# A vision tower of convolution, two-way scan and experts: M built first and in two parts, other work re-ordered, five banks for the first tiles, and warming products

## The chip, the cores and the metric

The kernel runs as one program on the 8 cores of one Trainium2 chip. Each core takes one half (4 mirrored halves, 4 plain ones) of one of 4 images, and no core talks to another. The metric is the device time of the slowest core in microseconds (us). Engines: PE does the matrix products (PEld is its weight load), DVE, ACT and POOL do elementwise work and reductions, SP issues the transfers.

## The reference, cut to what matters

```python
h = tok(x)                  # 1x1 conv to 16 channels, batch norm, relu, 1x1 conv to 9 weights per pixel;
                            # out = sum over 3x3 neighbours of weight * pixel; seen as 4096 tokens of 64
h = concatenate([cls_tok, h])
h = h + s5(layernorm(h), fwd) + flip(s5(flip(layernorm(h)), bwd))
                            # s5: x_t = Lbar * x_(t-1) + B_bar u_t (complex, 64 states); y = gelu(Re(C x) + D u)
n = layernorm(h); H = gelu(n @ W1 + b1)            # 256 wide
p = softmax(H @ Wg + bg); e = argmax(p)            # 8 experts
h = h + p[e] * (H @ Wd[e] + bd[e])                 # only the best expert's output counts
```

## The kernel before, in words

Every order is written by hand: each engine has one list of instructions, and semaphores tie the lists together. The first half, `front`, makes the tokens. DVE multiplies the nine shifted pictures by their weights (`multiply`, line 367, tile `a_prod`, 512 columns each), in 4 chunks of 9, and PE turns and sums each product into a bank of PSUM (`add_up`, line 450, four products of 128 columns). A product of chunk n may overwrite its buffer once PE has summed the one of chunk n-1. Before chunk 0, `reduce` and `weigh(0..2)` make the weights, and DVE adds their bias (line 353). After chunk p-1 ACT takes its sums and squares (`moments(p)`, lines 593 and 598), POOL makes 1/sqrt by a power and one Newton step (`norm(p)`, lines 722 to 734), DVE scales (`scale(p)`, line 378), PE turns the result (`turn_out(p)`, line 465) and ACT keeps it as `u` (`keep_u(p)`, line 608). All these stand inside the lists of the chunks, so an engine that waits in one holds up what is written behind it.

Between the chunks the matrices of the scan are made. POOL makes `MP`, `MQ` and from them `M = MP - MQ` (line 780); PE turns M (`enter_matrices`, line 485; `carry_matrices`, 511; `hidden_matrices`, 519 and 520) and ACT copies the results out. POOL likewise makes `N` from `MP`, `MQ` of C (line 797), and PE makes from it `KI` (`token_matrices`, line 499). `enter_other` (line 532) applies the matrices to the half of the tokens that the core reads only for its end state. The expert matrix Wd is split in two parts: the high part is a rounded copy by ACT (line 671), the low part a subtraction by POOL (line 803).

The second half, `tokens_out`, runs the scan, then 17 tiles of experts (8 of item 0, 8 of item 1, one for the two end tokens). For a tile PE makes 6 products of 512 columns (`speak`, line 1164) into a bank of `pE`, DVE multiplies by the gate (`multiply`, line 1511, tile `b_ms`) and folds (`fold`, line 1522). In between PE, ACT and DVE prepare item 1: `turn_out(1)` on PE (line 1075), `high_u(1)` on ACT (line 1243), `low_u(1)` on DVE (line 1447), `hide(1, 0)` and `hide(1, 1)` on PE (line 1108), four activations on ACT for each, four `part` on DVE (line 1456), and `judge(1)` on PE (line 1121), from which item 1's gate comes. The banks of the three tiles in flight are `pE = (bank[6], bank[4], bank[5])`, and tile n waits until tile n-3 is multiplied; `hide(1, 0)` and `hide(1, 1)` write `bank[0:2]`. `low_u(1)` stands in DVE's list between the multiplication of tile 0 and that of tile 1.

## Time and profile before

| what | value |
|---|---|
| median of 3 runs | 134.22 us (134.04 to 134.24) |
| the profiled execution's own time | 134.02 us |
| its longest span, first to last instruction (cores 2 and 6) | 132.2 us |
| spans of the 8 cores | 129.8 to 132.2 us |
| mean granted TensorE clock of a core | 0.951 to 0.987 |
| PE busy, share of the span | 114.3 us, 86% |
| DVE busy, share of the span | 96.1 us, 73% |

The trace is of that one execution. Its own time is 1.8 us more than the longest span, and 0.2 us under the median. A granted clock of 1.00 is the full 2.4 GHz, 0.50 is 1.2 GHz. A line number is one of the kernel before unless the text says otherwise; "x8" counts instructions of the trace, where every product of 32-bit floats appears as two.

### The profile page before, as it was taken

Reading aid. Unit: us, or ns where it says so; the run is one execution under the profiler, and the core shown is the slowest. Engines: PE = TensorE matmul, PEld = TensorE weight load, DVE = VectorE, ACT = ScalarE, POOL = GpSimd, SP = SyncE. Lnnn points to the kernel's source line nnn. Section 1 sums busy time; section 2 is a strip of 40 time slices with the busy share of each in tenths; the row PEclk is TensorE's granted clock in tenths of the full one; section 3 lists DMA queues with packets and bytes.
Section 4 is the critical chain, followed back from the end, with each engine's and each line's share of the span. In section 5 each row is a group of like instructions: output and inputs, shape, how many; then the busy total and the mean of one; then the engine's idle time right before and its main releaser. Section 6 shows DMA issues by size and latency. Waiting matters only on the chain.

```text
span 132.2 us, 1926 instructions; the slowest of 8 cores (129.8 to 132.2 us)
## 1 busy us (share of the span) xinstructions
PE 114.3 (86%) x601; PEld 86.9 (66%) x601; DVE 96.1 (73%) x271; ACT 48.7 (37%) x177; POOL 58.9 (45%) x121
## 2 busy tenths in 40 slices
PE   5976999999699699989999879993999969799840
PEld 2414979889599567968878639782866628456430
DVE  1893999959759167997915379578089893979983
ACT  4615008939949923080033136100215712200000
POOL 2758407987498699500000500045402660171480
PEclk9999559999999999999999999999599999999996
DMA  5699961000000000000000000000000010010101
GB/s 43 113 362 315 335 189 36 7 0 0 0 0 5 0 0 0 0 0 0 5 0 0 0 0 0 2 0 0 0 5 0 0 40 0 0 42 5 40 0 42
DMA packets 2829, 5.24 MB, mean 40 GB/s; under 512 B 322, under 2 KB 1218, under 8 KB 2818
## 3 DMA queue, kind: packets, MB, share of 16 engines
q1 hardware_dynamic: 2818, 5.11, 13.7%
q8 instruction: 5, 0.08, 0.3%
q14 instruction: 6, 0.05, 0.1%
HBM read 4.59 MB, written 0.52 MB: 39 GB/s over the span
## 4 chain that ended last, share of the span: by engine, by line
PE 58%; DVE 15%; ACT 11%; DMA 6%; POOL 4%; issue 3%; SPq 1%; POOLq 0%; ACTq 0%
PE bank L1164 11%; PE bank L450 11%; DMA a_img<-in_image 6%; PE bank L1026 4%; ACT a_sq L598 4%; PE bank L532 3%; PE bank L433 3%; POOL b_guess L1611 3%; PE bank L1015 2%; PE bank L1121 2%; DVE b_stats L1418 2%; PE bank L1051 2%; DVE b_half L1522 2%; PE bank L1149 2%; PE bank L499 2%
## 5 line engine op out<-in xcount | busy, mean ns | idle before, releaser
L1164 PE MATMUL bank<-WdP,b_hid 128*128 128x512 f32 (+1 forms) x102 | 28.0, 417 | 0.0
L1164 PEld LDWEIGHTS bank<-WdP,b_hid 128*128 128x128 f32 (+1 forms) x102 | 18.4, 190 | 5.1 <-issue 0.8
L367 DVE TENSOR_TENSOR a_prod<-bank,a_odd 128x512 f32<-128x512 f32 x24 | 15.6, 678 | 0.0
L1609 POOL TENSOR_SCALAR b_var<-b_mv 128x8 f32<-128x8 f32 (+1 forms) x3 | 0.7, 234 | 31.9 <-DVE b_mv L1422 31.9
L1511 DVE TENSOR_TENSOR b_ms<-bank,b_gate 128x512 f32<-128x512 f32 (+1 forms) x17 | 11.6, 685 | 1.8 <-PE bank L1164 1.3
L982 POOL TENSOR_TENSOR b_quarter<-b_half 128x256 f32<-128x256 f32 (+1 forms) x8 | 5.9, 740 | 15.6 <-DVE b_half L1522 15.5
L417 PE MATMUL bank<-a_idle 128*128 128x256 f32 (+1 forms) x18 | 8.8, 639 | 1.6 <-DVE a_y L288 1.6
L450 PE MATMUL bank<-consts,a_prod 128*128 128x128 f32 x48 | 8.6, 328 | 0.0
L367 DVE TENSOR_TENSOR a_prod<-bank,a_even 128x512 f32<-128x512 f32 x12 | 8.2, 680 | 0.1
L1522 DVE TENSOR_TENSOR b_half<-b_ms 128x256 f32<-128x256 f32 (+1 forms) x17 | 8.1, 482 | 0.1
L450 PEld LDWEIGHTS bank<-consts,a_prod 128*128 128x128 f32 x48 | 7.5, 216 | 0.5 <-DVE a_prod L367 0.2
L1026 PE MATMUL bank<-b_Z,N 128*128 128x256 f32 x32 | 7.6, 381 | 0.0
L450 PE MATMUL bank<-a_later,a_prod 128*128 128x128 f32 x48 | 7.5, 309 | 0.0
L450 PE MATMUL bank<-a_earlier,a_prod 128*128 128x128 f32 x48 | 7.5, 289 | 0.0
L417 PEld LDWEIGHTS bank<-a_idle 128*128 128x128 f32 x18 | 4.1, 244 | 4.8 <-issue 3.0
L598 ACT ACTIVATE a_sq<-bank,a_total 128x64 f32<-128x64 f32 x24 | 7.2, 325 | 0.1
L450 PEld LDWEIGHTS bank<-a_earlier,a_prod 128*128 128x128 f32 x48 | 6.9, 207 | 0.4 <-issue 0.2
L450 PEld LDWEIGHTS bank<-a_later,a_prod 128*128 128x128 f32 x48 | 6.8, 211 | 0.4 <-issue 0.4
L1233 ACT ACTIVATE b_y<-bank 128x256 f32<-128x256 f32 x8 | 3.0, 386 | 10.8 <-PE bank L1026 10.8
L1456 DVE TENSOR_TENSOR b_hid<-b_whole,b_hid 128x512 fp32r<-128x512 f32 (+1 forms) x10 | 6.6, 668 | 0.2
L1026 PEld LDWEIGHTS bank<-b_Z,N 128*128 128x128 f32 x32 | 5.9, 190 | 1.2 <-issue 0.5
L724 POOL TENSOR_TENSOR a_guess<-a_var,minus_half 128x8 f32<-128x8 f32 (+1 forms) x4 | 5.7, 1422 | 0.3
(265 smaller groups left out, 253.0 us busy)
## 6 DMA issues: line engine op xcount, KB each, us to landing
a_odd<-in_odd SPq DMA_DIRECT2D x4, 264.0 KB, 9.7
a_img<-in_image SPq DMA_DIRECT2D x2, 512.0 KB, 7.7
a_even<-in_even SPq DMA_DIRECT2D x4, 256.0 KB, 9.1
ffn<-in_ffn SPq DMA_DIRECT2D x1, 648.0 KB, 9.0
tokens<-b_res SPq DMA_DIRECT2D x4, 128.0 KB
a_ssm<-in_ssm SPq DMA_DIRECT2D x1, 320.0 KB, 6.6
consts<-in_consts SPq DMA_DIRECT2D x1, 132.0 KB, 6.5
bias<-in_bias SPq DMA_DIRECT2D x1, 128.0 KB, 10.8
```

What stands on the lines that cost most here:

```text
L367: vec.tensor_tensor(prod[:, k], wdyn[:, k].unsqueeze(1).broadcast_to([128, CHANNELS, PAIRS]), there, ALU.mult).then_inc(filtered, 1)
L417: nc.tensor.matmul(pIdle[n][:, 0:columns], idle[:, 0:128], idle[:, 128:128 + columns], start=True, stop=True)
L433: last = nc.tensor.matmul(pWd[n][:, 0:3 * PAIRS].rearrange("p (m j) -> p m j", j=BLOCKS)[:, :, j], y[:, a:a + 128], w2, start=(j == 0), st ...
L450: last = nc.tensor.matmul(pS[n][:, 128 * b:128 * b + 128], part, moved, is_transpose=True, start=(k == 0 and b == 0), stop=(k == TAPS - 1 ...
L598: last = nc.scalar.activation(sq[:, t, :], pS[p - 1][:, F * t:F * t + F], ACT.Square, scale=-float(F), bias=total[p % 2][:, t:t + 1], accu ...
L724: gp.tensor_tensor(y_, x, g.minus_half[0:P, 0:T], ALU.pow).then_inc(newton, 1)
L982: nc.gpsimd.tensor_tensor(to[0:P, 0:T], a[:, :, 0], a[:, :, 1], ALU.add).then_inc(adding, 1)
L1026: last = nc.tensor.matmul(pY[2 * d + r][:, q], g.N[:, n, d, slot:slot + 2, :], before(Z[n], d)[:, q], start=False, stop=(n == 1), skip_gro ...
L1164: last = nc.tensor.matmul(pE[n % NE][0:P], hid[i][value][:, h, t % 2, 128 * (t // 2):128 * (t // 2) + P], WdP[weight][:, h, :], start=(k = ...
L1456: vec.tensor_tensor(hid[i][1][:, h, par, c], whole[:, h, par, c], hid[i][0][:, h, par, c], ALU.subtract).then_inc(parted, 1)
L1511: vec.tensor_tensor(ms[n % 2][0:P].rearrange("p (e f) -> p e f", e=EX), pE[n % NE][0:P].rearrange("p (e f) -> p e f", e=EX), gate[i][0:P, ...
L1522: vec.tensor_tensor(half[k % 2][0:P, t % 2], a[:, 0], a[:, 1], ALU.add).then_inc(folded, 1)
```

## The change

It has seven parts.

1. M is kept as its two summands, `M[0]` and `M[1]` (with the sign in the coefficient), and made on POOL ahead of `norm(0)` and `norm(1)`. Each product of PE on M becomes two. The two halves of `enter_matrices` have a bank each and stand after (1, 2) and (1, 4) of the chunks, `hidden_matrices` after (1, 6), `turn_out(0)` after (2, 0), and chunk 2 waits for both copies of ACT, as it uses one of the banks.
2. `fine_angles` moves on DVE from chunk 0 to before it, ACT's rounding of them ahead of its first wait; `scale(0)` goes from (1, 1) to (1, 6).
3. `weigh(2)` moves behind the second sum of chunk 0. One more warming product of 512 columns stands before `reduce`, one before `weigh`, and one of 256 columns behind each of the first seven sums of chunk 0. The three of 256 columns ahead of the last `turn_out` are gone.
4. `enter_other(True, ...)` moves from chunk 2 into chunk 3, `enter_other(False, ...)` from chunk 3 to behind it.
5. N is made in two pieces, the first ahead of `norm(3)`, the second behind `last_normed`; `token_matrices` and ACT's copies are split likewise, and `enter_back(0)` and `enter_forward(0)` come before `within(FWD, 1)`.
6. The low part of Wd is made on POOL after the third `stated` of the scan, its high part on ACT after the copies of KI; DVE's low part of W1 and the parts of Wg move behind `states(FWD, 0)`.
7. `pE` has five banks, the two new ones `bank[0]` and `bank[1]`. `hide(1, 0)` moves behind tile 4 and waits until five tiles are multiplied; `turn_gate(0)`, `turn_out(1)` and `add_bias(0)` move behind tile 4, and DVE's `part(1, 0, ...)` behind tile 5. The order of transfers starts with `ident` ahead of the rows of chunk 0.

```diff
-        M = sb("M", [128, 2, SLOTS, F])
+        M = [sb(f"Mpart{m}", [128, 2, SLOTS, F]) for m in range(2)]
...
+        pLV = (g.bank[5], g.bank[2])
+        pToken = (g.bank[5], g.bank[6])
...
             def enter_matrices(quarter):
...
                 for n, (d, slot) in enumerate(pairs):
-                    last = nc.tensor.matmul(pM[:, 128 * n:128 * n + 128], M[:, d, slot:slot + 2, :], g.turn if quarter else g.ident,
-                                            start=(n == 0), stop=(n == 3), skip_group_check=True)
+                    for m in range(2):
+                        last = nc.tensor.matmul(pLV[quarter][:, 128 * n:128 * n + 128], M[m][:, d, slot:slot + 2, :],
+                                                g.turn if quarter else g.ident, start=(n + m == 0), stop=(n == 3 and m == 1),
+                                                skip_group_check=True)
...
-            keep_warm(4, CH, 0)
+            keep_warm(5, CH, 0)
             for n in range(4):
                 reduce(n)
+            keep_warm(1, CH, 0)
             pe.wait_ge(idle_made, 2)
-            for n in range(3):
+            for n in range(2):
                 weigh(n)
+            pe.wait_ge(ident_in, 16)
             for n in range(CHUNKS):
                 for k in range(TAPS):
                     add_up(n, k)
-                    if (n, k) == (0, 3):
+                    if n == 0 and k < 7:
+                        keep_warm(1, 256, n)
+                    if (n, k) == (0, 1):
+                        weigh(2)
+                    if (n, k) == (0, 7):
                         turn_in_ends()
                     if (n, k) == (1, 2):
+                        enter_matrices(0)
+                    if (n, k) == (1, 4):
+                        enter_matrices(1)
+                    if (n, k) == (1, 6):
+                        hidden_matrices()
+                    if (n, k) == (2, 0):
                         turn_out(0)
...
-                    if (n, k) in ((2, 6), (2, 7)):
-                        enter_other(True, k - 6)
...
+                    if (n, k) in ((3, 4), (3, 5)):
+                        enter_other(True, k - 4)
+            for t in range(2):
+                enter_other(False, t)
+            enter_end(nc, g, OTHER).then_inc(g.entered_other, 1)
             turn_out(CHUNKS - 1)
...
-    pE = (bank[6], bank[4], bank[5])
+    pE = (bank[6], bank[4], bank[5], bank[0], bank[1])
+    def speech(n):
+        return pE[n if n < 5 else (n - 5) % NE]
...
         def hide(i, h):
             if h == 0:
                 pe.wait_ge(u_made, i)
+            if i == 1 and h == 0:
+                pe.wait_ge(chosen, 5)
...
-            if n >= NE:
-                pe.wait_ge(chosen, n - NE + 1)
+            if n >= 5:
+                pe.wait_ge(chosen, n - 5 + 1 if n < 8 else n - NE + 1)
...
-            if i == 0 and t == 3:
-                turn_out(1)
-            if i == 0 and t == 4:
+            if i == 0 and t == 5:
                 hide(1, 0)
...
-            if i == 0 and t == 2:
+            if i == 0 and t == 4:
                 turn_gate(0)
-            if i == 0 and t == 3:
+                turn_out(1)
                 add_bias(0)
...
             if i == 0 and t == 3:
-                part(1, 0, 0)
                 scale(2)
             if i == 0 and t == 4:
-                part(1, 0, 1)
                 base(0)
             if i == 0 and t == 5:
+                part(1, 0, 0)
+                part(1, 0, 1)
                 low_u(2)
...
+        pool.wait_ge(stated, 3)
+        pool.wait_ge(g.wd_high, 1)
+        gp.tensor_tensor(g.WdP[1][:], g.Wd, g.WdP[0][:], ALU.subtract)
```

The first place is PE's list from tile 2 to `hide(1, 0)`. In the kernel before (a product writes `bank`; `b_gate` is the gate that is turned, `b_xn` the tokens of `turn_out(1)`, `bias` the `add_bias(0)`, `b_u` the input of `hide`, and a tile of experts is a row and its "x5"):

```order
L1164 MATMUL bank<-WdP,b_hid 128x512 [waits b_parted]
L1164 MATMUL bank<-WdP,b_hid 128x512 x5
L1139 MATMUL bank<-consts,b_gate 64x128 [waits b_dv]
L1075 MATMUL bank<-consts,b_xn 128x128 [waits b_normed]
L1075 MATMUL bank<-consts,b_xn 128x128 x3
L1164 MATMUL bank<-WdP,b_hid 128x512 [waits b_parted,b_chosen]
L1164 MATMUL bank<-WdP,b_hid 128x512 x5
L1149 MATMUL bank<-bias,b_gT 128x512 [waits b_u_made,b_gate_kept]
L1108 MATMUL bank<-b_u,W1P 128x512 [waits b_activated,b_u_made]
```

The same place in the changed kernel, from tile 3 on:

```order
L1172 MATMUL bank<-WdP,b_hid 128x512 [waits b_parted]
L1172 MATMUL bank<-WdP,b_hid 128x512 x5
L1172 MATMUL bank<-WdP,b_hid 128x512 [waits b_parted]
L1172 MATMUL bank<-WdP,b_hid 128x512 x5
L1146 MATMUL bank<-consts,b_gate 64x128 [waits b_dv]
L1080 MATMUL bank<-consts,b_xn 128x128 [waits b_normed]
L1080 MATMUL bank<-consts,b_xn 128x128 x3
L1157 MATMUL bank<-bias,b_gT 128x512 [waits b_u_made,a_bias_in,b_gate_kept]
L1115 MATMUL bank<-b_u,W1P 128x512 [waits b_activated,b_chosen,b_u_made]
```

Tiles 3 and 4 now stand ahead of the turning of `b_xn`, and the first product of `hide(1, 0)` has a wait for `b_chosen`, which counts DVE's multiplications. On DVE nothing moved there; in the changed kernel its list reads as follows from tile 0 to tile 2 (`b_stats`, `b_mv` belong to the end tokens, `b_u` is `low_u(1)`):

```order
L1517 TENSOR_TENSOR b_ms<-bank,b_gate 128x512 [waits b_dv,b_spoke]
L1424 BN_STATS b_stats<-bank 2x6 [waits b_turned_in]
L1428 BN_AGGR b_mv<-b_stats 2x2 [waits b_counted]
L1453 TENSOR_TENSOR b_u<-bank,b_u 128x512 [waits b_u_high]
L1517 TENSOR_TENSOR b_ms<-bank,b_gate 128x512 [waits b_spoke]
L1528 TENSOR_TENSOR b_half<-b_ms 128x256 [waits b_chosen]
L1517 TENSOR_TENSOR b_ms<-bank,b_gate 128x512 [waits b_folded,b_spoke]
```

`low_u(1)` still comes before the multiplications of tiles 1 to 4. The third place is PE's list of the first chunk; in the changed kernel it begins so (`a_y` is `weigh`, `a_prod` a product of DVE, `a_idle` a warming product):

```order
L425 MATMUL bank<-small,a_y 128x24 [waits a_relued]
L425 MATMUL bank<-small,a_y 128x24 x3
L442 MATMUL bank<-consts,a_prod 128x128 [waits a_filtered,a_ident_in]
L442 MATMUL bank<-consts,a_prod 128x128 x3
L409 MATMUL bank<-a_idle 128x256
L442 MATMUL bank<-consts,a_prod 128x128 [waits a_filtered]
L442 MATMUL bank<-consts,a_prod 128x128 x3
L409 MATMUL bank<-a_idle 128x256
L425 MATMUL bank<-small,a_y 128x24 [waits a_relued]
L425 MATMUL bank<-small,a_y 128x24 x3
```

Before, all three `weigh` stood ahead of the first sum, and the sums of the chunk followed each other with nothing between them.

## Rows read from the trace of the kernel before

**Rows 1.** The page's part on the chain that ended last, by engine.

```profile
PE 58%; DVE 15%; ACT 11%; DMA 6%; POOL 4%; issue 3%; SPq 1%; POOLq 0%; ACTq 0%
```

**Rows 2.** Spans and granted clock of two cores.

```profile
core 0: 130.3 us, clock 0.987
core 2: 132.2 us, clock 0.951
```

**Rows 3.** Chain of core 2: start us, us, what; parts do not overlap.

```profile
11.79 3.69 PE bank L433 x24
...
27.39 0.89 PE bank L485 x8
28.28 0.48 PE bank L450 x4
...
30.39 1.62 ACT a_sq L593 x16
32.04 2.48 ACT a_sq L598 x16
```

**Rows 4.** Timeline of DVE, core 2: start us, us, instructions, [idle before, releaser].

```profile
13.30 0.69 DVE L367 TENSOR_TENSOR a_prod<-bank,a_even 128x512 f32<-128x512 f32 x1
...
37.77 0.69 DVE L378 TENSOR_TENSOR a_xn<-bank,a_factor 128x512 f32<-128x512 f32 x1 [2.23 <-POOL a_factor L734]
...
47.28 1.15 DVE L401 BATCH_NORM_STATS2 a_last_stats<-bank 128x6 f32<-128x64 f32 x8 [3.70 <-PE bank L450]
```

**Rows 5.** Timeline of POOL, core 2, chunks 2 and 3.

```profile
34.68 0.20 POOL L722 TENSOR_SCALAR a_var<-a_var 128x8 f32<-128x8 f32 x1 [2.31 <-ACT a_sq L598]
...
37.53 0.20 POOL L734 TENSOR_TENSOR a_factor<-a_guess,a_corr 128x8 f32<-128x8 f32 x1
37.69 2.33 POOL L689 TENSOR_TENSOR a_MP<-a_ssm,a_Pc 128x1280 f32<-128x1280 f32 x1
...
46.95 3.03 POOL L797 TENSOR_TENSOR N<-a_MP,a_MQ 128x640 f32<-128x640 f32 x2
```

**Rows 6.** Windows of core 2: stretch, length, PE, PEld, DVE, ACT, POOL busy, PEclk, DMA.

```profile
13.60:20.30 6.70, 6.70 (x32) 5.94 (x32) 6.60 (x13) 0.78 (x5) 1.33 (x8) 0.50 0.78 254
92.50:95.50 3.00, 3.00 (x11) 2.47 (x10) 0.00 (x0) 0.36 (x2) 1.50 (x6) 0.51 0.00 0
```

**Rows 7.** Chain of core 2 from the last chunk to the scan.

```profile
50.39 0.87 PE bank L417 x4
...
56.06 0.59 ACT KI L676
...
62.66 0.86 PE bank L1015 x4
```

**Rows 8.** Timeline of core 2, all engines, at 52 us.

```profile
52.31 2.35 POOL L803 TENSOR_TENSOR WdP<-ffn,WdP 128x1024 fp32r<-128x1024 f32 x1
52.38 2.30 DVE L1398 TENSOR_TENSOR corr_last<-guess_last 128x8 f32<-128x8 f32 x1 [0.94 <-POOL guess_last L801]
```

**Rows 9.** Timeline of core 0, tiles of item 0, several engines.

```profile
91.12 0.21 PE L1043 MATMUL bank<-consts,small 64*2 64x64 f32 x1 [2.10 <-POOL small L1631]
91.27 1.65 PE L1164 MATMUL bank<-WdP,b_hid 128*128 128x512 f32 x6
...
94.12 0.69 DVE L1447 TENSOR_TENSOR b_u<-bank,b_u 128x512 fp32r<-128x512 f32 x1 [2.16 <-ACT b_u L1243]
94.73 0.68 DVE L1511 TENSOR_TENSOR b_ms<-bank,b_gate 128x512 f32<-128x512 f32 x1
...
96.97 0.69 DVE L1511 TENSOR_TENSOR b_ms<-bank,b_gate 128x512 f32<-128x512 f32 x1
...
99.74 0.96 PE L1108 MATMUL bank<-b_u,W1P 64*128 64x512 f32 x6
...
103.04 0.15 ACT L1243 CAST b_u<-bank 64x2 fp32r<-64x2 f32 x1
...
104.98 2.25 PE L1121 MATMUL bank<-b_hid,WgP 128*16 128x512 f32 x8 [1.33 <-DVE b_hid L1456]
```

More of the change, by code:

```diff
@@ L332, in vector @@
             link(last)
-            def fine_angles():
-                for d in range(2):
-                    last = vec.scalar_tensor_tensor(out=part_turn[:, d, :], in0=steps4[:], scalar=fine[:, 1, d:d + 1],
-                                                    in1=ang[:, d, :], op0=ALU.mult, op1=ALU.add)
-                last.then_inc(whole_turn, 1)
+            for d in range(2):
+                last = vec.scalar_tensor_tensor(out=part_turn[:, d, :], in0=steps4[:], scalar=fine[:, 1, d:d + 1],
+                                                in1=ang[:, d, :], op0=ALU.mult, op1=ALU.add)
+            last.then_inc(whole_turn, 1)
             def centre_b():
@@ L495, in token_matrices @@
                 for (d, which), slots in first.items():
[L496 removed]
+                    if d != way:
+                        continue
+                    n = which
                     for par in range(2):
                         slot = slots[par]
[L499 removed]
+                        last = nc.tensor.matmul(pToken[d][:, 128 * n:128 * n + 128], M0[:, d, 1 - par:3 - par, :],
                                                 N[:, 0, d, slot:slot + 2, :], start=(n == 0 and par == 0),
[L501 removed]
+                                                stop=(which == 1 and par == 1), skip_group_check=True)
                     if which == 0:
[L503 removed]
+                        nc.tensor.matmul(pToken[d][:, 128 * n:128 * n + 128], g.center, diag[:, d, :], start=False, stop=False,
                                          skip_group_check=True)
@@ L510, in carry_matrices @@
                 for n, (d, slot, to) in enumerate(ends):
-                    last = nc.tensor.matmul(pM[0:F, 128 * n:128 * n + 128], M[:, d, slot, :], to,
-                                            start=(n == 0), stop=(n == 3), skip_group_check=True)
+                    for m in range(2):
+                        last = nc.tensor.matmul(pM[0:F, 128 * n:128 * n + 128], M[m][:, d, slot, :], to,
+                                                start=(n + m == 0), stop=(n == 3 and m == 1), skip_group_check=True)
                 last.then_inc(w_out, 1)
@@ L517, in hidden_matrices @@
                 pe.wait_ge(m_made, 1)
-                pe.wait_ge(ffn_in, 32)
+                pe.wait_ge(ffn_in, 16)
                 nc.tensor.matmul(pHid[:, 0:HID], g.center, g.ffn[:, FFN["W1"]], start=True, stop=False, skip_group_check=True)
-                nc.tensor.matmul(pHid[0:F, HID:HID + 128], M[:, FWD, 4, :], g.ident, start=False, stop=True,
-                                 skip_group_check=True).then_inc(g.first_made, 1)
+                for m in range(2):
+                    last = nc.tensor.matmul(pHid[0:F, HID:HID + 128], M[m][:, FWD, 4, :], g.ident, start=False, stop=(m == 1),
+                                            skip_group_check=True)
+                last.then_inc(g.first_made, 1)
             def enter_other(far, t):
@@ L579, in tensor @@
             enter_own_first()
-            token_matrices()
+            token_matrices(FWD)
             turn_out_last()
+            token_matrices(BWD)
         def scalar(act):
```

124 lines of the change are left out of this document (52 added, 72 removed).

## The prediction, made before the changed kernel was run

> **What bounds the kernel now.** I read the chain that ended last first: PE stands for 58% of it, DVE for 15%, ACT for 11% [rows 1], so no engine is the bound everywhere and each stretch must be asked for the wait that ends last. The cores come second: core 0 needs 130.3 us at a mean clock of 0.987, core 2 132.2 us at 0.951 [rows 2]. The windows show two stretches of core 2 at half the clock, one in chunk 0 and one in the tiles of item 0 [rows 6]. Then the timelines. In chunk 0 DVE never stops: its first product ends at 13.30 + 0.69 = 13.99 [rows 4], and it is busy for 6.60 of 6.70 us while PE runs at half the clock [rows 6]. That half clock hides behind DVE. In chunks 2 and 3 the round trip of the layer norm ends last: ACT takes sums and squares (1.62 + 2.48 = 4.1 us [rows 3]), POOL needs 37.53 + 0.20 - 34.68 = 3.05 us for the factor [rows 5], and DVE waits for it, 2.23 us before `scale(2)` [rows 4]. From 50 us on PE works nearly without a stop up to the tiles. There, on core 0, PE waits 2.10 us for the end token at 91.12, and from then to `judge(1)` at 104.98, 13.86 us [rows 9], DVE sets the pace: `low_u(1)` at 94.12, and from then on multiplications with their folds at (96.97 - 94.73) / 2 = 1.12 us each [rows 9], then four `part`.
>
> **The change, part by part.** I walk core 2 to the tiles and core 0 through them.
>
> *Chunk 0.* The first sum can start at 13.99 instead of 15.49, when the three `weigh` of 3.69 us ended [rows 3]. PE then has 9 sums of 0.48 [rows 3], seven warming products of 0.87 / 2 = 0.435 [rows 7], one `weigh` (between 3.69 / 3 = 1.23 [rows 3], partly at half clock, and half of that; I take 0.8) and a small product of 0.2 (2 x 0.11, from 0.89 for 8 [rows 3]): 4.32 + 3.05 + 0.8 + 0.2 = 8.4, so the chunk ends at 22.4. DVE without `fine_angles` would have allowed an earlier end; the warming products use up the gain. Chunk 0 becomes bound by PE.
>
> *Chunk 1.* 9 sums 4.32; `enter_matrices` is 32 instructions on two summands where it was 16, so 4 x 0.89 = 3.56 [rows 3]; `hidden_matrices` 0.435 + 0.44 = 0.87. Together 8.75: chunk 1 ends at 31.15. ACT may start the moments of chunk 1 only behind `keep_u(0)`, which waits for `turn_out(0)`, now behind (2, 0): 31.15 + 0.48 + 0.15, and 0.2 for the copy, is 32.0. Before, they started at 30.4 [rows 3]. That M is ready 3 to 5 us sooner brings nothing here; its products, twice as many, are what is late. The factor comes at 32.0 + 4.2 + 0.1 + 3.05 = 39.4 and `scale(2)` starts at 39.5 instead of 37.77 [rows 4], 1.7 us later.
>
> *Chunk 3.* The product after `scale(2)` is there at 39.5 + 0.6 + 0.6 = 40.7. PE then has 8 sums 3.84, `turn_out(2)` 0.45 and two `enter_other` of 0.87 (four instructions of 256 columns, as [rows 7]): 6.03, end 46.7. Before it was 47.28 [rows 4]; this is where the 1.7 us come back, as the waiting `enter_other(False)` is out of the chunk. DVE's statistics end 1.75 later, at 48.5. POOL is later still: 39.4 + 2 x 2.35 for `MP`, `MQ` + 3.03 / 2 for the first N + 3.05 for `norm(3)` [rows 5] = 48.7, because N now stands ahead of the norm. `scale(3)` starts at 48.75, `turn_out(3)` at 49.4. Before it started 0.65 ahead of 50.39 [rows 7], at 49.74. Gain 0.3.
>
> *To the scan.* PE's list from there to `within(FWD, 0)` (62.66 [rows 7]) has the same products in another order. What goes is the wait for ACT's copy of KI, 0.59 [rows 7], behind which `enter_back(0)` now runs. Gain 0.5 to 0.6. DVE's long small operation of 2.30 us, stretched by POOL's low part of Wd of 2.35 us [rows 8], goes too, but PE does not wait for it: it worked until KI. I price this at nothing; if the scan waited on DVE it would be worth 2.1. Front in all: -0.8.
>
> The Trainium skill's page "SBUF — State Buffer", section "Who interferes with whom", says that a DVE operation with two SBUF inputs blocks fully against a GpSimd one that reads SBUF, whichever comes second. The trace agrees: 2.30 us [rows 8]. By this rule the moved subtraction could hold DVE's low part of W1 for up to 2.35 us; with it the sum would still be the one below, as DVE's next need there comes about 4 us later.
>
> *The tiles of item 0.* T is the end of PE's wait for the end token. Tile 2 cannot start sooner than before. A tile of six products takes about 1.47 (1.65 less the overlap [rows 9]). Now three tiles, the gate and `turn_out(1)` come before ACT's and DVE's part of `turn_out(1)`: 0.15 + 3 x 1.47 + 0.6, ACT 0.9, so `low_u(1)` starts at T + 6.0; it was 94.12 - 91.12 = T + 3.0 [rows 9]. Behind it in DVE's list are the multiplications of tiles 1 to 4, whose banks have long been full: 0.6 + 3 x 1.12 + 0.15 + 0.6 puts the fifth at T + 10.8. Only then may `hide(1, 0)` start. From a `hide` through its four activations to the copy behind them is 103.04 - 99.74 = 3.3 [rows 9], so `hide(1, 1)` starts at T + 14.2; from its start to `judge(1)` is 104.98 - 99.74 = 5.24 [rows 9]. `judge(1)` starts at T + 19.5 instead of T + 13.9: +5.7 us. Everything behind, from the logits of item 1 on, waits for it and is unchanged. DVE's order is the same, so its four `part` can't fill the time: it idles some 1.6 us before tile 5 and 2.2 us before `low_u(2)`.
>
> *The sum at full clock:* 134.0 - 0.8 + 5.7 = 138.9 (the profiled execution's own time; the median lies 0.2 above, which I leave out).
>
> *The clock.* The trace has both levels and shows what PE did before: full while PE works, half after a stretch of `weigh` and idling, and after the 2.1 us of idling at T [rows 6]. It fell on core 2 in the tiles but not on core 0, whose mean is higher [rows 2] and whose wait was 2.10 [rows 9]; so a wait of 2 us may cost the clock or not, and with 8 cores the slowest likely pays. Three places are new. In chunk 0 half clock was free and now isn't, since PE sets the pace: 0 to 1.7 us (half of 3.4, if the fall lasts half as long as in [rows 6]). PE has a new gap between (3, 0) and (3, 1), from 38.3 to 40.7, 2.4 us: 0 to 1.4 us in chunk 3. It has another before `hide(1, 0)`, T + 7.6 to T + 10.9: 0 to 1.2. I take about half of each, 2.2 in all: **141.1 us**.
>
> **The rivals.** (a) *The clock holds*: the warming products keep PE busy through chunk 0, and the two gaps pass as the gap of core 0 did. Then 138.9. For it: core 0. Against: the gaps are 2.4 and 3.3 us, longer than the one that cost core 2 its clock, and `weigh` is still there. It decides at a granted clock of 1.00 over chunk 0 on the slowest core. The skill's "TensorE: Matmul & The Clock Gate", section "What's actually happening", says that idling is the throttled state and activity releases it; by that, the eight added products would save the clock in chunk 0, and the time would be about 140.3, while the new gaps lose it.
>
> (b) *Faster*: the tile stretch costs nothing. The mechanism would be that DVE finds five tiles ready and runs them without PE, so that `judge(1)` is no later than T + 13.9; then 134.0 - 0.8 = 133.2. It decides at the start of `low_u(1)`: at T + 3 or sooner the gain stands. Against it are the two lists: three tiles before `b_xn` on PE, and `low_u(1)` before tile 1 on DVE. If half of the delay were made up, 136.
>
> (c) *Worse*: the clock is lost in all three places on one core, 138.9 + 1.7 + 1.4 + 1.2 = 143.2, or the gap before `hide(1, 0)` costs tile 5 and `hide(1, 1)` as well, 144.
>
> (d) *No change*: the tile stretch's loss is paid by the front, which then had to gain 5.7; the longest waits that go sum to under 3.
>
> **How the numbers follow.** The forecast (138.9 plus part of the clock, 139.7 to 142.6) has 0.52, (a) 0.23, (c) 0.12, half of the delay made up 0.06, (b) 0.05, (d) 0.02. The range leaves out (b), (d), and the far ends: 137.6 to 143.4. What can be told from no change for this kernel is 0.2%. Faster 0.05, same 0.02, slower 0.93.
>
> **What would show it.** In the changed kernel: chunk 0's last sum at 22.4 or later; `scale(2)` near 39.5 or later, with a gap of 2 us and more on PE before it; `turn_out(3)` within 0.5 us of 49.4 on a core with full clock; `low_u(1)` 6 us behind the end token and `judge(1)` 19 to 21 us behind it, with DVE idle twice in between. Wrong would be a core whose `judge(1)` comes under 16 us behind the end token, or a front that is over 2 us shorter.

## The result, and the profile after

The changed kernel takes 145.93 us (median of 4 runs, 145.32 to 146.2) against 134.23 us before on the same chip: a ratio of 1.085, 95% interval 1.079 to 1.091. Slower was right; 141.1 us, and a range up to 143.4, was too little. The profiled execution took 145.32 us. The cores have to be read one by one here, because they did not all lose the same. An execution is called slow when the cores of one die take over 1% longer than the other's at a lower clock; the profiled one is slow in this sense, and so are all those of e1 and e5, which therefore have no ratio and are read from stretches of single cores.

```profile
core 4: 143.5 us, clock 0.918
...
core 7: 138.6 us, clock 0.952
```

[Rows 2] had 0.987 and 0.951: the worst core of before has the clock of the best one of after. The page's chain (of core 4) has DVE at 21% instead of 15%, and "issue" at 6% instead of 3% [rows 1]:

```profile
PE 58%; DVE 21%; issue 6%; POOL 6%; ACT 5%; DMA 2%; POOLq 0%; DVEq 0%; ACTq 0%
```

**The front.** Below, a fall is the start of a stretch in which the granted clock is 0.50. The timeline of core 7, which kept its full clock up to the tiles (PE, then DVE; start us, us, instructions, idle before):

```profile
13.30 0.72 PE L442 MATMUL bank<-consts,a_prod 128*128 128x128 f32 x4 [0.36 <-DVE a_prod L368]
...
21.44 0.75 PE L442 MATMUL bank<-a_earlier,a_prod 128*128 128x128 f32 x4
...
40.80 1.34 PE L442 MATMUL bank<-consts,a_prod 128*128 128x128 f32 x8 [1.83 <-DVE a_prod L368]
...
49.66 0.66 PE L457 MATMUL bank<-consts,a_xn 128*128 128x128 f32 x4 [0.24 <-DVE a_xn L379]
```

```profile
12.46 0.69 DVE L368 TENSOR_TENSOR a_prod<-bank,a_even 128x512 f32<-128x512 f32 x1
...
39.45 0.69 DVE L379 TENSOR_TENSOR a_xn<-bank,a_factor 128x512 f32<-128x512 f32 x1 [4.29 <-POOL a_factor L736]
...
47.20 1.15 DVE L397 BATCH_NORM_STATS2 a_last_stats<-bank 128x6 f32<-128x64 f32 x8 [2.27 <-PE bank L442]
...
48.94 0.67 DVE L379 TENSOR_TENSOR a_xn<-bank,a_factor 128x512 f32<-128x512 f32 x1
...
51.14 0.17 DVE L1404 TENSOR_TENSOR corr_last<-guess_last 128x8 f32<-128x8 f32 x1 [0.32 <-POOL guess_last L801]
```

Cores start at different times, so the fair measure of the front is from DVE's first product to the end token. Before it is 91.53 - 13.30 = 78.23 us on core 2 (its first product in [rows 4], its half clock of chunk 0 in [rows 6]), and 78.2 to 78.5 on seven of the eight cores, whether they had 3.4 or 6.8 us of half clock in chunk 0. The eighth, core 6, has 79.55, as DVE waited 1.28 us for the transfer of `a_odd`. After it is 90.70 - 12.46 = 78.24 on core 7, but 79.8 on cores 2, 5 and 6, 81.35 and 81.2 on cores 0 and 3, and 82.95 on cores 1 and 4. The windows say which loss is which. Core 4, chunk 0, chunk 3, and twice in the tiles, as [rows 6] (the last figures are PEclk, DMA, GB/s):

```profile
14.00:21.00 7.00, 7.00 (x29) 6.22 (x29) 6.20 (x13) 0.46 (x1) 4.55 (x12) 0.51 0.63 199
44.50:48.50 4.00, 4.00 (x21) 3.94 (x21) 3.69 (x7) 3.84 (x17) 3.84 (x3) 0.57 0.00 0
96.00:99.50 3.50, 3.50 (x10) 2.73 (x9) 0.29 (x2) 0.20 (x1) 1.50 (x6) 0.51 0.00 0
...
106.00:113.00 7.00, 5.22 (x17) 3.38 (x19) 3.29 (x8) 2.42 (x4) 3.02 (x6) 0.52 0.06 19
```

Core 7, chunk 0, and the tiles:

```profile
14.00:21.00 7.00, 7.00 (x51) 6.68 (x49) 6.90 (x14) 0.38 (x1) 4.48 (x12) 1.00 0.71 215
...
91.00:94.50 3.50, 3.50 (x9) 2.74 (x10) 0.49 (x3) 0.20 (x1) 1.50 (x6) 0.52 0.00 0
101.00:108.00 7.00, 5.03 (x15) 3.29 (x17) 3.29 (x7) 2.42 (x4) 3.20 (x6) 0.52 0.06 19
```

In the same 7 us of chunk 0 PE is busy all the time on both, but gets through 29 instructions on core 4 and 51 on core 7. The losses add up: the fall in chunk 3 alone is worth 79.8 - 78.24 = 1.6 us (cores 2 and 6), half clock of 3.4 us in chunk 0 alone also 1.6 (core 5), both together 3.1 (core 0), and 6.8 us in chunk 0 82.95 - 79.8 = 3.1 on top of chunk 3 (cores 1 and 4).

**The tiles.** Timeline of core 4 (PE and DVE):

```profile
95.49 0.21 PE L1048 MATMUL bank<-consts,small 64*2 64x64 f32 x1 [2.10 <-POOL small L1646]
95.64 5.98 PE L1172 MATMUL bank<-WdP,b_hid 128*128 128x512 f32 x18
...
103.66 1.09 PE L1157 MATMUL bank<-bias,b_gT 64*128 64x512 f32 x2 [1.49 <-DVE b_u L1453]
107.78 1.65 PE L1115 MATMUL bank<-b_u,W1P 64*128 64x512 f32 x6 [3.03 <-issue]
109.36 2.93 PE L1172 MATMUL bank<-WdP,b_hid 128*128 128x512 f32 x6
...
112.35 1.31 PE L1115 MATMUL bank<-b_u,W1P 64*128 64x512 f32 x6
...
117.93 2.24 PE L1128 MATMUL bank<-b_hid,WgP 128*16 128x512 f32 x8 [1.35 <-DVE b_hid L1462]
```

```profile
102.82 0.69 DVE L1453 TENSOR_TENSOR b_u<-bank,b_u 128x512 fp32r<-128x512 f32 x1 [6.49 <-ACT b_u L1249]
...
107.00 0.67 DVE L1517 TENSOR_TENSOR b_ms<-bank,b_gate 128x512 f32<-128x512 f32 x1
```

With T the end token: `low_u(1)` T + 7.33 (T + 3.00 in [rows 9]), fifth multiplication done T + 12.2, `hide(1, 0)` T + 12.3, `hide(1, 1)` T + 16.9, `judge(1)` T + 22.4. All eight cores are alike: `judge(1)` at T + 22.2 to 22.8. Before, it was T + 13.86 on cores 0 and 4, and T + 15.3 to 15.4 on the other six, which lost the clock behind the end token. The "issue" that PE is said to wait for at 107.78 is the wait for five multiplications: the fifth ends at 107.67. From `judge(1)` to the end it is 25.6 us, 25.3 before.

### The profile page after: what moved, and what is told of

Same layout as the page of the kernel before. It is cut to its first block, busy times and chain, and to the rows that moved or that the text cites. A ratio compares the mean times of both kernels' runs of the same rounds, so it can differ in the third digit from the quotient of the medians.

```text
span 143.5 us, 2005 instructions; the slowest of 8 cores (138.6 to 143.5 us)
## 1 busy us (share of the span) xinstructions
PE 123.3 (86%) x639; PEld 94.3 (66%) x639; DVE 95.8 (67%) x271; ACT 49.1 (34%) x178; POOL 58.1 (40%) x120
## 3 DMA queue, kind: packets, MB, share of 16 engines
q1 hardware_dynamic: 2818, 5.11, 12.3%
## 4 chain that ended last, share of the span: by engine, by line
PE 58%; DVE 21%; issue 6%; POOL 6%; ACT 5%; DMA 2%; POOLq 0%; DVEq 0%; ACTq 0%
PE bank L1172 11%; PE bank L442 11%; PE bank L1031 4%; PE bank L409 4%; PE bank L476 2%; POOL b_guess L1623 2%; PE bank L1115 2%; PE bank L1020 2%; ACT a_sq L599 2%; PE bank L1128 2%; DMA small<-in_small 2%; PE bank L1157 2%; DVE b_stats L1424 2%; PE bank L1056 2%; DVE b_half L1528 2%
## 5 line engine op out<-in xcount | busy, mean ns | idle before, releaser
L1172 PE MATMUL bank<-WdP,b_hid 128*128 128x512 f32 (+1 forms) x102 | 29.4, 436 | 0.0
L1172 PEld LDWEIGHTS bank<-WdP,b_hid 128*128 128x128 f32 (+1 forms) x102 | 19.6, 201 | 6.0 <-issue 1.5
L409 PE MATMUL bank<-a_idle 128*128 128x256 f32 (+1 forms) x30 | 15.2, 629 | 1.6 <-DVE a_y L291 1.6
L409 PEld LDWEIGHTS bank<-a_idle 128*128 128x128 f32 x30 | 6.8, 258 | 6.1 <-issue 4.5
L379 DVE TENSOR_TENSOR a_xn<-bank,a_factor 128x512 f32<-128x512 f32 (+1 forms) x4 | 2.3, 580 | 10.1 <-POOL a_factor L736 10.1
L1621 POOL TENSOR_SCALAR b_var<-b_mv 128x8 f32<-128x8 f32 (+1 forms) x3 | 0.7, 233 | 19.5 <-DVE b_mv L1428 19.5
L442 PE MATMUL bank<-a_later,a_prod 128*128 128x128 f32 x48 | 8.4, 316 | 0.0
L442 PEld LDWEIGHTS bank<-a_later,a_prod 128*128 128x128 f32 x48 | 7.7, 212 | 0.5 <-issue 0.2
L1528 DVE TENSOR_TENSOR b_half<-b_ms 128x256 f32<-128x256 f32 (+1 forms) x17 | 7.5, 447 | 0.0
L1637 POOL TENSOR_TENSOR WdP<-ffn,WdP 128x1024 fp32r<-128x1024 f32 x1 | 2.5, 2470 | 9.7 <-DVE b_Z L1382 9.7
```

The source lines that it names most:

```text
L409: nc.tensor.matmul(pIdle[n][:, 0:columns], idle[:, 0:128], idle[:, 128:128 + columns], start=True, stop=True)
L442: last = nc.tensor.matmul(pS[n][:, 128 * b:128 * b + 128], part, moved, is_transpose=True, start=(k == 0 and b == 0), stop=(k == TAPS - 1 ...
L1172: last = nc.tensor.matmul(speech(n)[0:P], hid[i][value][:, h, t % 2, 128 * (t // 2):128 * (t // 2) + P], WdP[weight][:, h, :], start=(k == ...
L1528: vec.tensor_tensor(half[k % 2][0:P, t % 2], a[:, 0], a[:, 1], ALU.add).then_inc(folded, 1)
```

## The experiments

Theory: the mechanism of the prediction holds, and what it under-priced is PE's clock, in each of the three places. The rivals were, place by place, that the order costs more than worked out, or that the falls have another cause than PE's gaps. "Front" is from DVE's first product to the end token, "tiles" from there to `judge(1)`.

**e1, the tiles put back.** Changed front; on PE and DVE the tiles' part undone:

```diff
-    pE = (bank[6], bank[4], bank[5], bank[0], bank[1])
+    pE = (bank[6], bank[4], bank[5])
...
-            if i == 1 and h == 0:
-                pe.wait_ge(chosen, 5)
...
-            if i == 0 and t == 5:
+            if i == 0 and t == 3:
+                turn_out(1)
+            if i == 0 and t == 4:
                 hide(1, 0)
```

> The changed kernel with the tiles of item 0 put back: three banks, the order of the kernel before on PE and DVE, no wait of hide(1, 0) for five multiplications. All of the front stays changed. Theory: the tile stretch took 22.3 to 22.8 us from the end token to judge(1) on every core where it had been 13.9 to 15.4, so it is worth 7 to 8.6 us, of which some 3 are PE at half clock in it. The time is then 137.3 to 138.9 us, and judge(1) is 14 to 15.5 us behind the end token. Rival: only the order costs, 5.7 us, and the half clock comes with the changed front (it would fall in the tiles again). Then 140.2 us, and half clock for some 10 us behind the end token stays.

Measured: 138.99 us (4 runs, 136.2 to 139.1). Tiles 15.3 us on all cores; the half clock around `hide(1, 0)` is gone and that behind the end token stays. Front 78.2, 81.3 or 83.0, core by core. The tile part is worth 7 us, and the falls in the front up to 4.8 (83.0 against 78.2).

**e2, the tiles alone.** The same part, the other way round, on the kernel before.

> The kernel before with the tile part of the change alone: five banks, tiles 2 to 4 before the gate, turn_out(1) and add_bias(0), hide(1, 0) before tile 5 and waiting for five multiplications, DVE's four part behind tiles 5 and 6. The front is that of before. Theory: the half clock in the tiles comes from the new gap of PE before hide(1, 0) and stands there without the changed front: judge(1) 22 to 23 us behind the end token, 134.2 + 7 to 8.6 = 141.2 to 142.8 us. Rival: without the changed front the clock holds there, judge(1) 19.5 us behind the end token, 139.9 us.

Measured: 142.12 us, ratio 1.057 (1.052 to 1.062), as the theory had it. All eight cores fall to half clock ahead of `hide(1, 0)`, without the changed front. Five also fall at the end token (tiles 22.5 to 22.8), three do not (20.8 to 21.0). Core 3, then core 1:

```profile
91.62 6.00 PE L1171 MATMUL bank<-WdP,b_hid 128*128 128x512 f32 x18
...
103.78 1.65 PE L1115 MATMUL bank<-b_u,W1P 64*128 64x512 f32 x6 [3.03 <-issue]
```

```profile
91.01 4.38 PE L1171 MATMUL bank<-WdP,b_hid 128*128 128x512 f32 x18
...
101.55 1.65 PE L1115 MATMUL bank<-b_u,W1P 64*128 64x512 f32 x6 [3.04 <-issue]
```

Three tiles take 4.38 us at full clock, 6.00 where it fell: 1.6 us.

**e3, half of the order.** PE's gate and `turn_out(1)` back ahead of tile 3; the wait for five stays.

```diff
+            if i == 0 and t == 3:
+                turn_out(1)
             if i == 0 and t == 5:
                 hide(1, 0)
...
-            if i == 0 and t == 4:
+            if i == 0 and t == 2:
                 turn_gate(0)
-                turn_out(1)
+            if i == 0 and t == 3:
                 add_bias(0)
```

> The changed kernel with PE's order half put back: turn_gate(0) again behind tile 2, turn_out(1) ahead of tile 3, add_bias(0) behind tile 3. hide(1, 0) still stands ahead of tile 5 and waits for five multiplications, and DVE's list stays changed. Theory: low_u(1) starts 3.0 to 3.7 us behind the end token instead of 7.3, the fifth multiplication then ends at about 3.0 + 0.6 + 4.3 + 0.6 = 8.5, and PE, with tiles 3 and 4 to do, has hardly a gap before hide(1, 0) at 8.5 to 9 (12.3 in the changed kernel); the clock stays up there, which is worth another 1.3 before hide(1, 1). The time is 145.9 - 3.5 - 1.3 to 2.8, so 139.6 to 141.1 us. Rival: the wait for the fifth bank is what costs, and the order matters little: 144 us or more.

Measured: 141.88 us, ratio 1.054 (1.046 to 1.062), 0.8 over the range that I expected; tiles 17.6 to 18.2, and fronts of up to 83.7, on cores 0 and 6, where DVE also waited 0.89 and 1.39 us for the transfer of `a_odd`. Core 3:

```profile
100.28 0.97 PE L1115 MATMUL bank<-b_u,W1P 64*128 64x512 f32 x6 [1.44 <-issue]
```

`hide(1, 0)` comes at T + 9.5 after a gap of 1.44 us, and at full clock (0.97 us where it took 1.65). Of the 7 us, 22.4 - 17.8 = 4.6 hang on the place of `turn_gate(0)`, `turn_out(1)` and `add_bias(0)`, and 17.8 - 15.3 = 2.5 on the wait for five tiles and DVE's changed list. By an estimate, 3.1 of the 4.6 are order and 1.5 clock: every core of e3 still falls behind the end token (1.5 us), so that its tiles would be 16.4 at full clock, against 19.5 in e5.

**e5, gaps of the tiles filled.** Nobody reads these products.

```diff
             if i == 0 and t == 2:
+                warm(bank[5], 4)
                 turn_in(2)
             if i == 0 and t == 5:
+                pe.wait_ge(chosen, 1)
+                warm(bank[6], 7)
                 hide(1, 0)
```

> The changed kernel with products of 256 columns that nobody reads in PE's two gaps of the tiles of item 0: four ahead of the end token (into the bank of tile 2), seven ahead of hide(1, 0) (into the bank of tile 0, behind its multiplication). Theory: of the 22.3 to 22.8 us from the end token to judge(1), 3 us are the half clock, which these idle gaps bring on. With them filled low_u(1) comes 6.0 us behind the end token, hide(1, 0) 10.9, judge(1) 19.5, with the clock at 1.00 throughout; the time is 145.9 - 3 = 142.9 us. Rival: the half clock is not brought on by the gaps, and falls as before; then judge(1) stays at 22.4 and the time at 145.9 or, as the added products delay something, above.

Measured: 143.86 us (6 runs, 141.4 to 144.9): 1.0 over what I expected, as the slowest core still pays in the front (83.0 on core 2). The tiles are clear: seven cores hold 1.00 there and have `judge(1)` at T + 19.50 to 19.57. Core 0:

```profile
90.62 0.21 PE L1048 MATMUL bank<-consts,small 64*2 64x64 f32 x1 [0.38 <-POOL small L1654]
90.77 4.38 PE L1177 MATMUL bank<-WdP,b_hid 128*128 128x512 f32 x18
...
97.19 1.09 PE L1162 MATMUL bank<-bias,b_gT 64*128 64x512 f32 x2 [1.49 <-DVE b_u L1461]
98.21 3.29 PE L1087 MATMUL bank<-W,consts 128*128 128x256 f32 x14
101.43 0.96 PE L1120 MATMUL bank<-b_u,W1P 64*128 64x512 f32 x6
...
110.14 2.24 PE L1133 MATMUL bank<-b_hid,WgP 128*16 128x512 f32 x8 [1.32 <-DVE b_hid L1470]
```

So 22.4 was 19.5 of order, as predicted, and 2.9 of clock. The eighth core fell at T + 8, behind the 1.49 us of waiting that were not filled, and has T + 21.2.

**e6, the gap of chunk 3 filled.**

```diff
+                    if (n, k) == (3, 0):
+                        keep_warm(5, 256, 2)
```

> The changed kernel with five products of 256 columns that nobody reads in PE's gap behind the first sum of chunk 3, where it waits for the product behind scale(2). Theory: the gap brings the half clock of 3.4 us on in chunk 3 (seen on six of eight cores), which is worth 1.7 us from there to the end token. Filled, no core shows it, and the time is 145.9 - 1.7 = 144.2 us. Rival: the fall comes from chunk 0 or from the sums' own lulls and stays; then 145.9 to 147.

Measured: 142.6 us, ratio 1.062 (1.053 to 1.070), 1.6 better than expected. No core falls in chunk 3. I had not expected that none falls at the end token either (tiles 20.7 to 21.2), though that gap was left alone. Core 0 behind the filled gap:

```profile
38.00:46.00 8.00, 8.00 (x55) 7.55 (x54) 5.47 (x9) 7.93 (x38) 7.51 (x8) 1.00 0.00 0
91.00:98.00 7.00, 5.25 (x25) 4.17 (x26) 2.08 (x6) 1.04 (x3) 1.70 (x7) 1.00 0.00 0
```

**e4, e11: chunk 0.** e4 is the changed kernel without the seven warming products of 256 columns:

```diff
-                    if n == 0 and k < 7:
-                        keep_warm(1, 256, n)
```

e11 is e1 with `weigh(2)` back ahead of the first sum:

```diff
-            for n in range(2):
+            for n in range(3):
                 weigh(n)
...
-                    if (n, k) == (0, 1):
-                        weigh(2)
```

> The changed kernel without the seven warming products of 256 columns in chunk 0. Theory: chunk 0 is bound by PE, and each of the seven is work on that path, 0.44 us at full clock and more at half clock. Without them the last sum of chunk 0 ends where DVE's last product lets it, near 21.5 instead of 22.4 to 25.3, and the time falls by 1 to 4 us, to 142 to 145. Rival: they hold the clock up, and without them PE runs at half clock through chunk 0 and beyond: no gain, or up to 2 us slower, 146 to 148.

> The kernel with the changed front and the tiles as before (139.0 us), with weigh(2) back ahead of the first sum. Theory: chunk 0 is bound by what PE has to do, and the order of it matters little; the first sum starts 0.9 later, the last one 0 to 0.5 later, 139.0 to 139.5 us. Rival: PE's early start is worth what it moves, 1.2 us, which is then lost: 140.2. Third: add_bias(2) waits no longer, DVE runs ahead and nothing is lost, with fewer cores at half clock: under 138.5.

e4: 143.04 us, ratio 1.065 (1.055 to 1.075). The front is 76.8 us on two of the three cores whose only fall is 3.4 us in chunk 0 (79.85 with the products): they cost 3.0 there. It is 78.3 on the third, where DVE waited 1.39 us for the transfer of `a_odd`. On cores that fall in chunk 3 only it is 78.1 to 78.6 instead of 79.8: 1.2 to 1.7. Five of eight cores fall in chunk 0 without the products, two of them for 6.8 us, and the same numbers do with them. So they were 1 to 3 us of plain work on PE, and did not hold the clock.

e11: 135.25 us, ratio 1.010 (1.005 to 1.016), 3.7 us under e1, where I expected no gain. The half clock of chunk 0 lasts 3.4 us at most, and only one core falls in chunk 3. At full clock the front is 77.7 us (core 6) instead of 78.2, so 0.5 of the gain is order and the rest clock. Windows of core 0:

```profile
14.00:21.00 7.00, 7.00 (x38) 6.25 (x38) 6.90 (x15) 0.67 (x1) 4.78 (x13) 0.76 0.76 264
```

The third of the three expectations came true in its outcome; whether DVE's running ahead is the reason is not shown. In the nine kernels with the new chunk 0 and `weigh(2)` inside it, 24 of 72 cores stay at half clock for 6.8 us; in the three with `weigh(2)` ahead (e11, e13, e14) none of 24. It is not the only cause: before, with all `weigh` ahead, four cores have 6.8 us too. There DVE sets the pace, and the four have fronts of 78.2 to 78.5 like the others.

**e7, M in one part.** e1, with POOL adding `M[1]` to `M[0]`, and 21 products fewer.

```diff
-            gp.tensor_tensor(M[1][:], over(Bd[:, :, 1, :], 2), fan(k_(5)), ALU.mult).then_inc(m_made, 1)
+            gp.tensor_tensor(M[1][:], over(Bd[:, :, 1, :], 2), fan(k_(5)), ALU.mult).then_inc(parts_made, 1)
+            pool.wait_ge(parts_made, 2)
+            gp.tensor_tensor(M[0][:], M[0][:], M[1][:], ALU.add).then_inc(m_made, 1)
...
-                    for m in range(2):
+                    for m in range(1):
```

> The kernel with the changed front and the tiles as before (139.0 us), in which POOL adds the two parts of M into one, so that enter_matrices, carry_matrices and hidden_matrices have one product where they had two (21 fewer products of 128 columns, 21 x 0.11 = 2.3 us). Theory: PE sets the pace of the changed front from chunk 0 to the end token, so that the second part's products are on the path: scale(2) 1.8 us sooner, the end token up to 2 us sooner, 137 us. Rival (the step of the prediction): what chunk 1 loses comes back in chunk 3, and only scale(2) moves: 139.0. Third: POOL's added sum makes norm(0) late, and DVE waits longer for it: 139 to 141.

Measured: 135.31 us (11 runs, 134.5 to 136.8 and one of 146.1), ratio 1.008 (1.004 to 1.012). On the cores with full clock till then `scale(2)` comes 25.0 us behind DVE's first product instead of 39.45 - 12.46 = 27.0, and the front of the cores that fall in chunk 3 alone is 77.6 instead of 79.8. The second part's products cost 2.2 us, and nothing of it came back in chunk 3. The time is 1.7 below the 137 that I expected; no core of this profile has 6.8 us of half clock in chunk 0 and a fall in chunk 3 as well, as four of e1 do; why is not shown.

**e12, the ends early.** e1 with `turn_in_ends` behind the fourth sum.

```diff
-                    if (n, k) == (0, 7):
+                    if (n, k) == (0, 3):
                         turn_in_ends()
```

> The kernel with the changed front and the tiles as before (139.0 us), with turn_in_ends back behind the fourth sum of chunk 0. In the changed kernel scale(0) waits for POOL's norm(0), 0.67 us on a core with full clock and 3.07 on one at half, as its input comes behind the eighth sum. Theory: DVE has products in stock there and PE is the one that is late, so the wait is free: 139.0 us, with scale(0) on time. Rival: the wait holds up the products of chunk 1 and is worth 0.7 to 3 us: 136 to 138.3.

Measured: 138.68 us (6 runs), ratio 1.026 (1.018 to 1.033). Cores without a fall in the front have 78.27, those with both 83.0, as in e1. DVE's wait ahead of `scale(0)`, up to 3.07 us, is free.

**e8, e9: what is worth keeping.** e8 is the kernel before with N, `token_matrices` and KI in two pieces, `enter_back(0)` first, and the low parts of Wd, W1 and Wg later. e9 adds the four products ahead of the end token. Of e8, against the kernel before:

```diff
-            token_matrices()
+            token_matrices(FWD)
             turn_out_last()
+            token_matrices(BWD)
...
-        first_end()
-        pe.wait_ge(end_kept, 2)
-        within(FWD, 1, True)
         pe.wait_ge(g.u_made, 5)
         enter_back(0)
+        first_end()
         enter_forward(0)
+        pe.wait_ge(end_kept, 2)
+        within(FWD, 1, True)
```

> The kernel before with the late part of the front changed alone: N ahead of the last norm in two parts, token_matrices and the copy of KI in two, enter_back(0) ahead of the first end, the low parts of Wd, W1 and Wg moved behind the scan's start. M, chunk 0, the order of the sums and the tiles are those of before. Theory (the prediction's term): the wait for KI of 0.59 us goes, 133.6 us. Rival: DVE's stall of 2.30 us also counts, and the time is 132 to 132.5. Third: N ahead of norm(3) makes scale(3) late and eats the gain, 134.2 or more.

> The kernel before with the late part of the front (133.46 us alone) and four products of 256 columns, which nobody reads, in PE's gap ahead of the end token. Theory: the gap of 2.1 us costs the half clock on some cores, which makes judge(1) 15.4 us behind the end token instead of 13.86; filled, all cores show 13.86, and the slowest core gains up to 1.5: 132 to 132.8 us. Rival: the slowest core is one that pays in chunk 0 and not there, or the added products make the end token late: 133.5.

e8: 133.46 us, ratio 0.993 (0.989 to 0.997); front 77.45 on six cores instead of 78.2: 0.77. DVE's stall of 2.30 us [rows 8] is gone here too, and brings nothing more. Core 3, PE without a gap through what was the wait for KI:

```profile
54.89 1.89 PE L1003 MATMUL bank<-u,LV 128*128 128x256 f32 x8
56.72 0.38 PE L1062 MATMUL bank<-uC,carry 64*128 64x1 f32 x2
57.02 0.28 PE L1064 MATMUL bank<-uC,KI 128*64 128x1 f32 x2
```

e9: 132.41 us, ratio 0.987 (0.984 to 0.990); `judge(1)` at T + 13.83 to 13.87 on all cores.

**e10, e14: a faster kernel.** e10 is e7 without the seven products, with the gaps of chunk 3 and of the end token filled; e14 also has `weigh(2)` ahead. e13 is the whole changed kernel with `weigh(2)` ahead and all three gaps filled. The edits are those shown for e4, e5, e6, e7 and e11.

> The kernel with the changed front and the tiles as before, with M added into one on POOL (135.3 us alone), without the seven warming products in chunk 0, and with PE's gaps filled in chunk 3 (five products) and ahead of the end token (four). Theory: the warming products are 7 x 0.44 = 3.1 us on PE's path where chunk 0 fell to half clock, the fall in chunk 3 is 1.7 and that in the tiles 1.5 of which the slowest core bears some; the end token comes at 88 to 89.5, judge(1) 13.86 behind it, 131 to 132 us. Rival: without the warming products chunk 0 is bound by DVE as before and by the round trip of the norm behind it, so that the front gives no more than the late part does: 133 to 134.

> The whole changed kernel with weigh(2) back ahead of the first sum, and PE's three gaps filled (five products in chunk 3, four ahead of the end token, seven ahead of hide(1, 0)). Theory: weigh(2) between the sums makes the half clock of chunk 0 last 6.8 us instead of 3.4; put back, the end token comes at 90.9 to 92.2, judge(1) 19.5 behind it, the end 25.5 behind that and 1.8 around it: 137.7 to 139.0 us, which is the prediction's sum at full clock (138.9). Rival: the half clock of 6.8 us comes with the products of 256 columns and returns at the same rate: 142 us.

> The kernel with the trimmed front (131.13 us: no warming products in chunk 0, M added into one, two gaps filled) with weigh(2) back ahead of the first sum. Theory: the half clock of 6.8 us, which five of its cores show, becomes one of 3.4, and the slowest core gains some 1.3: 129.8 us. Rival: here the sums themselves leave PE idle between products of DVE, so that it is these gaps that keep the clock down and not weigh(2); the half clock of 6.8 stays, and DVE's order gives nothing: 131.1 us, or worse by the later first sum, 132.

e10: 131.13 us, ratio 0.978 (0.975 to 0.981). e14: **129.3 us**, ratio **0.966** (0.961 to 0.971), faster than both kernels. Its front is 74.7 to 75.1 us on seven cores, `judge(1)` at T + 13.8 to 13.9 on all. Five cores show half clock for 3.4 us in chunk 0. On three of them the front is 74.7 as on the cores without, so it is free there again. The other two, cores 6 (75.05) and 3 (75.95), are those whose DVE waited for the transfer of `a_odd`, 0.29 and 1.16 us. So on core 3, one of the two with the longest span, most of the 1.3 us is a transfer and not the clock. DVE of core 3, and its windows in chunk 0 and at full clock behind it:

```profile
14.15 1.29 DVE L368 TENSOR_TENSOR a_prod<-bank,a_odd 128x512 f32<-128x512 f32 x2 [1.16 <-DMA a_odd<-in_odd]
```

```profile
13.50:17.00 3.50, 3.07 (x15) 2.67 (x15) 2.81 (x6) 0.72 (x1) 1.75 (x10) 0.51 1.03 372
17.00:52.00 35.00, 33.53 (x229) 29.72 (x228) 28.02 (x69) 21.39 (x115) 26.31 (x36) 1.00 0.10 34
84.00:110.00 26.00, 23.40 (x114) 16.29 (x114) 19.68 (x52) 8.42 (x21) 10.68 (x23) 1.00 0.02 5
```

e13: 140.77 us, ratio 1.047 (1.041 to 1.053), 1.8 over the range that I expected. No core has the 6.8 us of half clock in chunk 0, as expected; the miss is in the tiles. Two cores keep the full clock to the tiles' end, with spans of 135.2 and 135.7 us. Four fall behind the wait of 1.49 us ahead of `add_bias(0)`, as one did in e5, and have `judge(1)` at T + 21.2. Core 4:

```profile
99.08 1.09 PE L1162 MATMUL bank<-bias,b_gT 64*128 64x512 f32 x2 [1.49 <-DVE b_u L1461]
100.11 4.98 PE L1087 MATMUL bank<-W,consts 128*128 128x256 f32 x14
```

The seven filling products take 4.98 us there (3.29 in e5) and themselves make `hide(1, 0)` late.

## Why the prediction missed

**Tiles, order.** Predicted `low_u(1)` T + 6.0, fifth tile T + 10.8, `hide(1, 0)` T + 10.9, `hide(1, 1)` T + 14.2, `judge(1)` T + 19.5. At full clock (e5): 5.7, 10.6, 10.8, 14.3, 19.5. Each is within 0.3 us.

**To the scan.** Predicted -0.5 to -0.6 for KI's wait and nothing for DVE's stall. From `turn_out(3)` to the end token: 91.53 - 49.74 = 41.79 before, 90.70 - 49.66 = 41.04 after, and 0.77 in e8. Right, 0.2 more than stated. The stall of 2.30 [rows 8] is 0.17 now and was free (e8).

**Chunks 0 to 3.** Predicted -0.3. Reckoned from the first product, `turn_out(3)` stood at 49.74 - 13.30 = 36.44 and stands at 49.66 - 12.46 = 37.20: +0.8. PE starts on chunk 1 at 22.03 (the row at 21.44 ends a little behind that, as products overlap), which is 22.03 - 12.46 = 9.6 where 22.4 - 13.30 = 9.1 was predicted: the first sum 0.15 later than priced, chunk 0 itself 22.03 - 13.30 = 8.7 and not 8.4. Another 0.3 came in chunk 1. That 39.5 and 49.4 look met by core 7 (39.45, 49.66) is an accident of its early start. Front at full clock: 0.0 instead of -0.8. Between `scale(2)` and the statistics behind chunk 3 time did come back: the first is 27.0 - 24.5 = 2.5 us later than before, the second 34.74 - 33.98 = 0.8 (core 7 against [rows 4]). But that does not make the doubled products free. Without them (e7) all 2.2 us reach the end token. What came back is what the re-ordering gives either way; that it was `enter_other(False)` leaving the chunk fits the lists, and no run tests it alone.

**The base.** The sum "at full clock" set out from 134.0, the time of core 2, and added 5.7 reckoned from core 0. Core 2's tiles were 15.36, core 0's 13.86 [rows 9], so the sum still held 1.5 us of half clock behind the end token. With these 1.5 and core 2's late start (13.30 - 12.46 = 0.84) taken out, and 0.0 for the front in place of -0.8, full clock is 134.0 - 1.5 - 0.84 + 5.7 = 137.4 us. In e5, the changed kernel with the gaps of the tiles filled, core 0 keeps the full clock till the end of its tiles, with its first product at 12.39 and a span of 135.6 us; with the 1.8 us that the time is longer than the longest span, that is 137.4. The predicted 138.9 was 1.5 too high, which hid part of the next error.

**The clock, the step that failed.** "I take about half of each, 2.2 in all". Chunk 0 was priced 0 to 1.7 and cost 1.6 to 3.1; the fall lasted 6.8 us on the slowest cores, which [rows 6] had shown (6.70 us at 0.50), and I halved it to 3.4. Chunk 3 was priced 0 to 1.4 and cost 1.6. The tiles were priced 0 to 1.2 and cost 2.7 to 3.3: 1.4 to 1.6 behind the end token, for which I had no term (it stood unseen in the base), and 1.3 to 1.5 around `hide(1, 0)`. On core 4 that is 4.7 + 2.9 = 7.6, and 137.4 + 7.6 = 145.0 against 145.32. Against the 2.2 that I allowed, and leaving out the end token, the falls cost 3.1 + 1.6 + 1.4 = 6.1; the largest part of the 3.9 that are missing is chunk 0, 3.1 where half of 1.7 was taken. The mechanism, PE's new gaps, was right in chunk 3 and in the tiles, where filling the gaps took the falls away. In chunk 0 it was right that half clock costs once PE sets the pace, and not that the warming products might hold the clock (e4). The second mistake was to take a half where there are eight cores: if a third of the cores pay in full, as for the 6.8 us in chunk 0 (24 of 72), the slowest of eight nearly always does. Rival (c) had all three places lost, but at 1.7 + 1.4 + 1.2.

The Trainium skill's "TensorE: Matmul & The Clock Gate", section "What's actually happening", says that activity releases the throttle. For the gaps the runs agree (e5, e6, e9). In chunk 0 PE was busy for 7.00 of 7.00 us at 0.51, warming products and all, so there more work did not bring the clock back, and the time of 140.3 that I drew from the rule was far off.

The rule of the Trainium skill's page "SBUF — State Buffer", section "Who interferes with whom", bore on the moved subtraction. An instruction of DVE beside it was indeed held, and it was free as forecast, since DVE's next need came at 69.92 (core 7):

```profile
63.80 2.47 POOL L1637 TENSOR_TENSOR WdP<-ffn,WdP 128x1024 fp32r<-128x1024 f32 x1 [9.74 <-DVE b_Z L1382]
```

```profile
63.98 2.33 DVE L1553 CAST WgP<-ffn 128x16 fp32r<-128x16 f32 x1
...
69.92 1.15 DVE L1424 BATCH_NORM_STATS2 b_stats<-bank 128x6 f32<-128x64 f32 x8 [3.31 <-PE bank L1056]
```

The instruction held is a cast with one input in SBUF, 0.41 us in the kernel before, and not, as I had named, W1's subtraction, which took 0.42 us. So this row does not bear out the rule as the prediction used it, on two inputs.

**Open.** Why the half clock of chunk 0 lasts 3.4 us on one core and 6.8 on the next is not settled, nor why filling chunk 3's gap spared the end token's in e6. It is not the fall in chunk 3 by itself: cores 5 and 7 of the changed kernel had none there and fell at the end token all the same. That the place of `weigh(2)` matters is shown; through what is not.

## What to carry to other kernels

When a change makes PE the one that sets the pace, every stretch of half clock that was free before is charged, at about half its length: look for them in the windows of all cores, and price the worst core's stretch, not an average. Each new wait of PE ahead of long products is a candidate for a fall, worth 1.5 us in this kernel; a few products that nobody reads in that gap are cheap, and the same products on a path that PE bounds are pure cost (e4). A short wait left open can undo it: in e13 four cores fell behind one of 1.49 us and ran the filling products of the next gap at half clock, where they held up the work behind them. And look for waits on transfers before a lost microsecond is put down to the clock. When the time is that of the slowest core, take the whole sum along one core.
